# Attention's q and k norms computed with tokens on partitions, and k taken ahead of q

## The edit

The squares are taken by ScalarE straight from PSUM, k first and then q. The sums over a head are now made with the squares as the stationary operand, 128 tokens at a time, and `head` (16 columns) as the moving one: tokens come out on partitions, 8 tiles x 16 heads = 128 values a partition for k and as many for q, in bank 7. The root, the clamp and the reciprocal work on these. ScalarE repeats each inverse 8 times (`wide`), and TensorE carries `wide` back to channels on partitions by multiplying with the identity, into the banks that q and k were copied out of. VectorE multiplies from there. The matmuls of v stand between the carrying back of k and of q. The copies of v out of PSUM stand behind both multiplications. The covariance goes to bank 6 in place of bank 0.

```diff
@@ ScalarE
-                    a.wait_ge(qk_ns, 1)
-                    a.activation(sq[:, :, :].rearrange("p a f -> p (a f)"),
-                                 PS[:, 0:4, :].rearrange("p a f -> p (a f)"), ACT.Sqrt).then_inc(qk_nrm, 1)
+                    for n, s in enumerate((1, 0)):
+                        a.wait_ge(qk_ps, n + 1)
+                        a.activation(sq[:, s, :], PS[:, 2 * s:2 * s + 2, :].rearrange("p a f -> p (a f)"),
+                                     ACT.Square).then_inc(qk_sq, 1)
+                    for n, s in enumerate((1, 0)):
+                        a.wait_ge(qk_ns, n + 1)
+                        a.activation(inv[:, s].rearrange("p t h -> p (t h)"), by_token(s), ACT.Sqrt)\
+                         .then_inc(qk_nrm, 1)
+                        a.wait_ge(qk_inv, n + 1)
+                        a.activation(wide[:, s].rearrange("p t (h d) -> p (t h) d", d=HD),
+                                     inv[:, s].rearrange("p t h -> p (t h)").unsqueeze(2)
+                                     .broadcast_to([128, 2 * NB * HALVES * HEADS, HD]), ACT.Copy).then_inc(qk_wide, 1)
@@ TensorE
-                    for s in range(2):
+                    for s in (1, 0):
                         for k in range(2):
                             mm = t.matmul(PS[:, 2 * s + k, :], W0[:, s, :], LL[:, BANK * k:BANK * k + BANK],
                                           start=True, stop=True)
-                    mm.then_inc(qk_ps, 1)
+                        mm.then_inc(qk_ps, 1)
+                    def norms(n, s):
+                        t.wait_ge(qk_sq, n + 1)
+                        for m in range(2 * NB):
+                            mm = t.matmul(by_token(s)[:, 16 * m:16 * m + 16], sq[:, s, 128 * m:128 * m + 128],
+                                          K["head"][:, :], start=True, stop=True)
+                        mm.then_inc(qk_ns, 1)
+                    def back(n, s):
+                        t.wait_ge(qk_wide, n + 1)
+                        for m in range(2 * NB):
+                            c = 128 * (m % 4)
+                            mm = t.matmul(PS[:, 2 * s + m // 4, c:c + 128],
+                                          wide[:, s, m, :],
+                                          K["ident"][:, :], start=True, stop=True)
+                        mm.then_inc(qk_back, 1)
+                    norms(0, 1)
+                    t.wait_ge(qk_nrm, 1)
+                    norms(1, 0)
+                    t.wait_ge(qk_sb, 1)
+                    back(0, 1)
...
-                    t.wait_ge(qk_sq, 1)
-                    for s in range(2):
-                        for k in range(2):
-                            mm = t.matmul(PS[:, 2 * s + k, :], K["sum8"][:, :],
-                                          sq[:, s, BANK * k:BANK * k + BANK], start=True, stop=True)
-                    mm.then_inc(qk_ns, 1)
+                    t.wait_ge(qk_sb, 2)
+                    back(1, 0)
                     t.wait_ge(qk_done, 1)
...
-                            mm = t.matmul(PS[:, 0, 128 * b:128 * b + 128], KT[:, b, mt, :], KT[:, b, mt, :],
+                            mm = t.matmul(PS[:, 6, 128 * b:128 * b + 128], KT[:, b, mt, :], KT[:, b, mt, :],
...
                     t.wait_ge(cov_sb, 1)
+                    t.wait_ge(qk_done, 2)
@@ VectorE
-                    v.wait_ge(qk_ps, 1)
-                    v.tensor_copy(qk, PS[:, 0:4, :].rearrange("p (a k) f -> p a (k f)", k=2))
-                    v.drain()
-                    v.tensor_tensor(sq[:, :, :], qk[:, :, :], qk[:, :, :], ALU.mult)
-                    v.drain().then_inc(qk_sq, 1)
+                    for n, s in enumerate((1, 0)):
+                        v.wait_ge(qk_ps, n + 1)
+                        v.wait_ge(qk_sq, n + 1)
+                        v.tensor_copy(qk[:, s, :], PS[:, 2 * s:2 * s + 2, :].rearrange("p a f -> p (a f)"))
+                        v.drain().then_inc(qk_sb, 1)
+                    def invert(n, s):
+                        v.wait_ge(qk_nrm, n + 1)
+                        v.tensor_scalar(inv[:, s], inv[:, s], 1e-12, None, ALU.max)
+                        v.drain()
+                        v.reciprocal(inv[:, s], inv[:, s])
+                        v.drain().then_inc(qk_inv, 1)
+                    def scale(n, s):
+                        v.wait_ge(qk_back, n + 1)
+                        v.tensor_tensor(qk[:, s, :], qk[:, s, :], PS[:, 2 * s:2 * s + 2, :].rearrange("p a f -> p (a f)"),
+                                        ALU.mult)
+                        v.drain().then_inc(qk_done, 1)
+                    invert(0, 1)
+                    invert(1, 0)
+                    scale(0, 1)
+                    scale(1, 0)
                     v.wait_ge(v_ps, 1)
...
-                    v.wait_ge(qk_nrm, 1)
-                    v.tensor_scalar(sq[:, :, :], sq[:, :, :], 1e-12, None, ALU.max)
-                    v.drain()
-                    v.reciprocal(sq[:, :, :], sq[:, :, :])
-                    v.drain()
-                    v.tensor_tensor(qk[:, :, :], qk[:, :, :], sq[:, :, :], ALU.mult)
-                    v.drain().then_inc(qk_done, 1)
```

More of the change, by code:

```diff
@@ L377, in attention @@
                 sem(n) for n in ("w_qkv", "w_rest", "consts", "ll_done", "scaled"))
-            qk_ps, qk_sq, qk_ns, qk_nrm, qk_done = (sem(n) for n in ("qk_ps", "qk_sq", "qk_ns", "qk_nrm", "qk_done"))
+            qk_ps, qk_sb, qk_sq, qk_ns, qk_nrm, qk_inv, qk_back, qk_done = (
+                sem(n) for n in ("qk_ps", "qk_sb", "qk_sq", "qk_ns", "qk_nrm", "qk_inv", "qk_back", "qk_done"))
             v_ps, v_done = sem("v_ps"), sem("v_done")
@@ L386, in attention, with by_token @@
             sq = sb("sq", [128, 2, NB * NTOK])
+            wide = sb("wide", [128, 2, 2 * NB, 128])
+            qk_wide = sem("qk_wide")
+            inv = sb("inv", [128, 2, 2 * NB, HALVES * HEADS])
             KT = sb("KT", [128, NB, 2, 128])
+            def by_token(s):
+                return PS[:, 7, 128 * s:128 * s + 128]
             COV = sb("COV", [128, NB, 128])
@@ L434, in _ @@
                                           start=True, stop=True)
-                    mm.then_inc(qk_ps, 1)
+                        mm.then_inc(qk_ps, 1)
+                    t.wait_ge(consts, 16)
+                    def norms(n, s):
[17 more added lines that the diff above has]
+                    back(0, 1)
                     for b in range(NB):
@@ L443, in _ @@
                     mm.then_inc(v_ps, 1)
-                    t.wait_ge(consts, 16)
-                    t.wait_ge(qk_sq, 1)
-                    for s in range(2):
-                        for k in range(2):
-                            mm = t.matmul(PS[:, 2 * s + k, :], K["sum8"][:, :],
-                                          sq[:, s, BANK * k:BANK * k + BANK], start=True, stop=True)
-                    mm.then_inc(qk_ns, 1)
+                    t.wait_ge(qk_sb, 2)
+                    back(1, 0)
                     t.wait_ge(qk_done, 1)
@@ L526, in _ @@
                     v.wait_ge(cov_ps, 1)
-                    v.scalar_tensor_tensor(out=COV[:, :, :], in0=PS[:, 0, :].rearrange("p (b c) -> p b c", b=NB),
+                    v.scalar_tensor_tensor(out=COV[:, :, :], in0=PS[:, 6, :].rearrange("p (b c) -> p b c", b=NB),
                                            scalar=1.0 / NTOK,
```

## The program it belongs to

```python
def _l2norm(t):
    return t / jnp.maximum(jnp.linalg.norm(t, axis=-1, keepdims=True), 1e-12)

qkv = _conv1x1(ll, qkv_w).reshape(B, 3, nh, hd, N)      # B=8, nh=8, hd=8, N=256
q = _l2norm(jnp.swapaxes(qkv[:, 0], -1, -2))
k = _l2norm(jnp.swapaxes(qkv[:, 1], -1, -2))
v = jnp.swapaxes(qkv[:, 2], -1, -2)
attn = jnp.clip(jnp.einsum('bhnd,bhmd->bhnm', q, k) * scale, -32.0, 32.0)
_, idx = jax.lax.top_k(attn, N // 2)                    # keep half of the tokens
# softmax over the kept ones, times v, projection, group norm; then the other layers
```

## Baseline

| what | value |
| --- | --- |
| median of 3 runs | 3834.14 us |
| the profiled execution | 3832.3 us |
| its span | 3830.5 us |
| busy over the span: PE, DVE, ACT, POOL | 3118.5, 3042.8, 2905.1, 906.9 us |
| busy from 0 to 62 us: PE, DVE, ACT, POOL | 20.83, 36.04, 9.69, 4.54 us |
| granted TensorE clock from 0 to 62 us, from 62 to 85 us | 0.81, 0.63 of full speed |
| last instruction of `attention` on VectorE (L561) starts at | 70.64 us |
| first instruction of `top_k` on VectorE (L876) starts at | 71.81 us |

### Profiler output for the unedited kernel

The page is one execution under the profiler, slowest core; times in us unless marked ns, Lnnn a source line. Parts: engine busy times, 40 slices in busy tenths (PEclk is TensorE's granted clock), DMA queues, the critical chain, the costliest instruction groups (busy, mean ns, idle before and its releaser), DMA issues. The chain is left out here.

```text
span 3830.5 us, 59879 instructions
## 1 busy us (share of the span) xinstructions
PE 3118.5 (81%) x22980; PEld 1192.0 (31%) x22980; DVE 3042.8 (79%) x3268; ACT 2905.1 (76%) x2960; POOL 906.9 (24%) x973
## 2 busy tenths in 40 slices
PE   3777559999999999899999999996576776776665
PEld 2555322333333333233333333332122222222212
DVE  5888659999999999599999999983666656656555
ACT  2777338999999999499999999982456556556564
POOL 2000010000000000000000000000777777777775
PEclk7677679999999999999999999998787887887677
DMA  2200000000000000000000000002122222222211
GB/s 79 85 1 1 1 1 1 2 1 2 1 1 2 1 2 1 1 1 2 1 2 1 1 2 1 2 1 43 53 58 69 58 63 65 57 64 64 58 52 43
DMA packets 104038, 90.48 MB, mean 24 GB/s; under 512 B 84640, under 2 KB 85152, under 8 KB 103744
## 3 DMA queue, kind: packets, MB, share of 16 engines
q0 software_dynamic: 28672, 58.78, 5.5%
q1 hardware_dynamic: 68256, 26.48, 2.7%
q10 hardware_dynamic: 6816, 1.16, 0.2%
HBM read 66.38 MB, written 19.96 MB: 23 GB/s over the span
## 5 line engine op out<-in xcount | busy, mean ns | idle before, releaser
L1467 PE MATMUL PS<-adder_layer_Z,c_second 128*32 128x512 f32 x16896 | 1844.0, 594 | 68.3 <-ACT adder_layer_Z L1520 38.3
L1520 ACT ACTIVATE adder_layer_Z<-adder_layer_CP,AN 128x2048 f32 x984 | 1873.4, 2016 | 30.0 <-PE PS L1467 29.2
L1574 DVE TENSOR_SCALAR adder_layer_Z<-adder_layer_CP,AW 128x2048 f32 x1128 | 1370.4, 1282 | 35.1 <-PE PS L1467 30.5
L1467 PEld LDWEIGHTS PS<-adder_layer_Z,c_second 128*32 128x32 f32 x16896 | 644.3, 110 | 1267.6 <-issue 1191.2
L1943 POOL DMA_INDIRECT sampler_G<-neighbours,sampler_IDX x896 | 855.2, 955 | 342.1 <-issue 272.8
L1581 DVE SCALAR_TENSOR_TENSOR adder_layer_Z<-adder_layer_CP,AW,adder_layer_Z 128x1024 f32<-128x1024 f32 x384 | 476.4, 1282 | 33.5 <-issue 33.5
L2210 ACT ACTIVATE sampler_HY<-PS,G_grids 128x512 f32<-128x512 f32 x512 | 308.5, 685 | 225.3 <-PE PS L2088 139.0
L1988 DVE TENSOR_TENSOR sampler_G<-sampler_G,PS 128x1792 f32<-128x1792 f32 x64 | 129.4, 2021 | 155.9 <-DMA sampler_G<-neighbours,sampler_IDX 151.8
L2097 PE MATMUL PS<-sampler_HXM,G_grids 32*128 32x512 f32 x128 | 96.1, 839 | 192.9 <-DVEq L2021 192.2
L2212 ACT ACTIVATE sampler_HY<-sampler_HY 128x2048 f32<-128x2048 f32 x128 | 244.5, 1910 | 9.3 <-issue 0.7
L1427 POOL MEMSET adder_layer_CP<- 128x4624 f32 x2 | 7.9, 3954 | 1015.2 <-POOLq L1422 1015.1
(11 more groups left out here) (357 smaller groups left out, 2603.3 us busy)
## 6 DMA issues: line engine op xcount, KB each, us to landing
sampler_G<-neighbours,sampler_IDX POOLq DMA_INDIRECT x896
neighbours<-P SPq DMA_DIRECT2D x16, 578.0 KB, 7.1
neighbours<-sampler_HT SPq DMA_DIRECT2D x232, 32.0 KB, 2.0
X<-in_x SPq DMA_DIRECT2D x4, 512.0 KB, 6.5
out<-X SPq DMA_DIRECT2D x8, 256.0 KB, 3.2
W<-in_w SPq DMA_DIRECT2D x1, 896.0 KB, 8.7
c_second<-const_second SPq DMA_DIRECT2D x1, 864.0 KB, 10.2
WB<-in_l SPq DMA_DIRECT2D x1, 864.0 KB, 6.0
```

Source lines behind the costliest of these rows:

```text
L1467: mm = t.matmul(PS[32 * j:32 * j + 32, k, :], K["adder_out"][:, 32 * i:32 * i + 32], Z[:, r % SLOTS, j, c:c + BANK], start=False, stop=Fal ...
L1520: op = a.activation(z(r, j), seen(ch, ty, tx), ACT.Relu, bias=ANf[:, weight(ty, tx, j, i)])
L1574: op = v.tensor_scalar(z(r, j), seen(ch, ty, taps[0]), AWf[:, weight(ty, taps[0], j, i)], 0.0, ALU.subtract, ALU.max)
```

## Forecast, written ahead of the run

The prediction took the phase as a serial chain across engines with a barrier behind it. Transposes 14.7 us earlier and about 1 us from a faster covariance made about 16: 3834.1 - 16 = 3818 us, range 3810 to 3825.

## Timing with the edit

New time over old: 0.9956, so close to no change.

The changed kernel takes 3816.03 us (median of 6 runs, 3814.84 to 3820.72) against 3834.11 us of the kernel before (median of 6, 3830.22 to 3834.75): ratio 0.9956, 95% interval 0.9943 to 0.9969, which is 17 us less, between 12 and 22. The medians differ by 18.1 us.

What follows compares the result with a forecast made beforehand.

Steps and rivals of the forecast that it cites:

- A serial chain with a barrier behind it, so that a gain in it is kept: Phase making q and k: a serial chain across engines before a barrier; every later phase should inherit what its end gains.
- 12.95 us for 2048 values become 0.81 for 128: VectorE's reciprocal in the q and k phase: 12.95/16 = 0.81 us once it works on 128 values.
- its opening: Start of the prediction: from q and k ready (22.82 us) to k's transposes (51.73), VectorE's reciprocal alone takes 12.95 us.
- The sum up to the transposes, 37 us: New chain up to k's transposes: they start at about 37 us, not 51.73, which is 14.7 us less.
- the way from the widened k to the end of q's way back: TensorE after widening at 27.9 us: k's way back to 31.7, v's matmuls to 34.5, q's way back to 36.5 to 38.
- The eight sums of k: TensorE sums k's squares in 8 matmuls with 16 columns, near 0.22 us each, until 24.6 us.
- All added work on the chain: some 11 us of TensorE, two wide copies of ScalarE: Added TensorE work (some 11 us) and ScalarE's two wide copies are on the chain and already in the sum.
- About 1 us from a faster covariance: After k's transposes: TensorE, with shorter rests, may run the covariance faster, about 1 us more gained.
- VectorE's copies of v and sums of k fit before the covariance is there: On VectorE, these move behind the scaling but fit before the covariance is there; no time was charged for them.
- The way to the other side, a lower clock in the stage that follows: Stage from 85 to 800 us: granted clock 0.76 instead of 0.79 would add about 21 us, ending at 3839.

## Afterwards

### Why the prediction was right, and where it was off

**The main cause.** The phase that makes q and k is a chain across engines, and it now hands over to the next phase at 52.88 us in place of 71.81. Two things shorten it: k is taken ahead of q, and the reciprocals work on 128 values each (0.95 us) in place of 2048 for both (12.95 us). Neither alone gives the 18.9 us. With k ahead of q but norms as wide as before the next phase started at 63.43 us (8.4 us gained; the whole time 3822.56 against 3831.64); with narrow norms but q and k in one step at 66.20 us (5.6 us gained; 3829.13 against 3831.64, not sure in the whole time). Together they give 4.9 us more than the two apart, 18.93 against 13.99. These starts are of one execution of each kernel; the whole times, of 6 to 27 runs, point the same way: 17 us together (12 to 22), 9 (5 to 12) and 2.5 (-1 to 6.5) apart. The kernel with k ahead also has the squares on ScalarE and the later copies of v.

The reason is read from the kernel with k ahead and wide norms. Its transposes of k start at 35.23 us, as early as in the changed kernel (35.05). Narrow norms do have k scaled 2.6 us sooner, at 32.51 in place of 35.15, but TensorE is then still busy with the matmuls of v and the way back of q, up to 35.05. So the narrow norms gain nothing ahead of the transposes; they gain behind them. With wide norms q's reciprocal, again 6.55 us, pushes back all that VectorE has to do after it: the covariance, done at 42.03, is taken up at 47.83, 5.80 us later (1.17 us in the changed kernel), and TensorE, behind rests of 5.9 and 6.6 us, runs the transposes, the covariance and the product with it at about half its clock (granted 0.51 to 0.53). Of the 10.55 us between that kernel and the changed one, 4.6 are this wait; 5.7 are slower TensorE groups behind the transposes' start (2.6 up to the product of the covariance, 3.1 behind it), and 0.2 lie ahead of the transposes.

**A serial chain with a barrier behind it, so that a gain in it is kept.** Right: the phase gives 18.93 us and the time falls by 18.1 (medians), 12 to 22 by the interval. The rest of the program took 3756.8 to 3763.1 us in seven profiles of kernels in which it is the same, 6.3 us of noise on any single run. Part of the phase's own gain is chance too: the first matmuls of q and k took 5.74 us before and 5.43 after.

**12.95 us for 2048 values become 0.81 for 128.** Right in mechanism, 0.95 us measured: at 6.25 ns a value, 128 values are 0.80 us, and 0.15 us is a fixed part. But the saving of 12 us is a gross one: with q and k in one step the reciprocal fell by 11.2 us and root and clamp by 2.4, but widening (1.91 us) and way back (5.41 us) stood in the chain and 5.6 us were left. The prediction had these terms in its sum; its opening put the weight on the reciprocal, where the order of k and q turned out to give more when each was done alone.

**The sum up to the transposes, 37 us.** They started at 35.05. The mis-sized term is the way from the widened k to the end of q's way back, forecast to end at 36.5 to 38 and ended at 35.2: the matmuls of v took 2.05 us, not 3, and q's way back 2.05 where up to 3.8 was allowed for, since TensorE was at its full clock by then (granted 1.00 from 31.2 to 37 us). k's, at first on the lower level, took 3.52 (forecast 3.78). The eight sums of k, priced at 0.22 us each, took 1.85 us, 0.23 each; the row named for that price shows only the 0.40 us of one, which overlaps the next.

**All added work on the chain: some 11 us of TensorE, two wide copies of ScalarE.** Wrong in part. The sums and ways back took 9.4 us (1.85 + 1.96 + 3.52 + 2.05) where the sums alone had taken 5.37. Only k's widening is on the chain: q's was done at 30.16 us and its way back began at 33.16. And one thing had no term: squares on ScalarE put q's square and a table load of 1.28 us ahead of k's root, which starts at 24.89 though its sums are done at 24.21. With the squares back on VectorE, and so without that load, the next phase still started 1.1 us later, at 53.97, of which some 0.55 us, an estimate, is the later end of the first matmuls in that execution (23.07 us in place of 22.52).

**About 1 us from a faster covariance.** Under-sized: the transposes and the covariance gave 0.93 + 1.73 = 2.66 us. That this is the clock is shown by the kernel before with 20 matmuls added ahead of them, whose results are overwritten: the same two groups fell from 1.97 and 3.78 us to 1.09 and 2.05, and the stretch from the transposes to the next phase from 20.08 to 17.40. The granted clock says so too: 0.57 from 52 to 60 us behind a rest of 18.7 us, and 1.00 in the same window where TensorE was kept busy. The Trainium skill, "TensorE: Matmul & The Clock Gate" (section "What's actually happening"), has the mechanism, a gate that lowers the clock by how busy TensorE has been; the profiles agree.

**VectorE's copies of v and sums of k fit before the covariance is there.** Wrong: this step failed. The covariance was done at 39.25 us and taken up at 40.42. With VectorE's copies of v put behind the product with the covariance instead, it was taken up at once and the stretch from transposes to product was 5.02 us, not 6.14. The step overlooked that the faster clock, which it counted as a gain, also brings the covariance forward to a time when VectorE is still busy: with 1.97 and 3.78 us for the two groups the covariance would have been done at 35.05 + 1.97 + 1.11 + 3.78 = 41.9 us, an estimate, and nothing would have waited. The two errors, 1.7 us too little from the clock and 1.1 too much from VectorE, nearly cancel.

So the phase gave 18.9 us where about 16 were forecast. Of the 3 us between, 1.95 lie ahead of the transposes, 0.5 is what the two errors leave, and 0.72 come from the last stretch, for which the forecast had no term; there the 16 small matmuls took 3.96 us in place of 4.44, as the clock fell later in them.

**The way to the other side, a lower clock in the stage that follows.** Not seen in the changed kernel: that stage, moved by 19 us, was granted 0.79 as before. Its price, 21 us for a clock of 0.76, is far too high by the one execution that had such a clock. In the kernel before with the 20 added matmuls the stage was granted 0.76 and its matmuls took 557.76 us in place of 543.96, yet the rest of the program was 3.8 us longer, which is within the noise above. Busy time of TensorE is not time of the chain there.

### What to carry to other kernels

When a transposed, narrower layout makes a slow operation short, add up the way there and back: alone it gave 5.6 us where the reciprocal fell by 11.2, and it paid in full only once the operands went through one behind the other, so that one's way back runs while another's step is computed. Splitting a serial step so that the operand needed first goes ahead gave more here, 8.4 us; then look at what the second operand's long instruction pushes back on the same engine, and at what stands ahead of the first operand in another engine's order: the scaled k waited 2.5 us for TensorE's work on v and q, and its transposes put ahead of q's way back were not tried. In a chain with long rests of TensorE, price every group behind a rest at both clocks.

### What the runs showed of the hardware

The same last stretch of the phase, from the product of the covariance to the next phase, took 11.69 us in the changed kernel, 12.41 before, 14.83 with k ahead and wide norms, and 13.87 with the copies of v late, with the same matmuls in it: TensorE's clock level is a term of up to 3 us in 12 here. An earlier start of a group does not ensure an earlier end: the last 16 matmuls went from 43.18 to 49.31 us in the last of these and from 44.52 to 48.48 in the changed kernel.

Even the first matmuls of the kernel, of the same shapes and behind the same rest, took 5.24 to 6.63 us in seven executions. They begin with their weight loads 0.85 us apart and go on with 0.43; the change comes at different times, near 20.6 us in the changed kernel and 21.4 in the kernel before. The granted clock of the profile does not show this first rise: it stands at 1.00 for the whole of these matmuls.

Small matmuls cost nearly the same with 16 and with 128 columns. With 16 columns one took 0.23 us at the higher level (1.85 for 8) and 0.43 at the lower (one start to the next, with the copies of v late, where 0.50 was granted); with 128 columns 0.26 (2.05 for 8) and 0.47 (3.78 for 8, 0.50 granted). So 16 sums with 16 columns, at a granted 0.55, were slower (6.38 us) than four with 512 at a granted 0.68 (5.37 us).
